# A graph layer on one core: chunk 0 gathered from x, rows centred on TensorE, h scaled on GpSimd between two chunks

### What is the reference?

```python
# n = 12,500 nodes of 64 channels; 212,500 edges sorted by dst, 32 edge channels; 2 heads of 64
h  = maximum(layernorm(x), 0)
hn = layernorm(h, ln1_g, ln1_b)
q, k, v = hn @ Wq + bq, hn @ Wk + bk, hn @ Wv + bv
e  = edge_attr @ We
alpha = sum(q[dst] * (k[src] + e), -1) / sqrt(64)      # per edge and head
a  = softmax of alpha over the edges of one dst
agg = segment_sum(a * (v[src] + e), dst)
out = agg @ Wp + bp + h
out = out + gelu(layernorm(out, ln2_g, ln2_b) @ W1 + b1) @ W2 + b2
return x + out
```

### Which lines change?

The first chunk's source rows are gathered raw from x, into the second half of `z`, as soon as its indices are turned, and are normalised in place in the first half. TensorE takes the mean off each row: it transposes two rows' tiles at once and multiplies by a matrix I - 1/C; ScalarE writes the square and the positive part from PSUM, and the second normalisation needs no first scaling. GpSimd multiplies h by its 1/deviation behind the gathers of chunk 0. Rows lie in blocks of four per partition. The work of stage 1 has one fixed order on each engine, with five parts of x, the edge lists, weights and columns interleaved; the accumulator is zeroed in pieces during chunk 0 of the edge phase, by ScalarE and VectorE. The row of ones in `hnT` comes by DMA. All DMAs of stage 1 are issued by SyncE.

```diff
-PARTS, PT = 4, 25
+LN_PARTS = ((0, 16), (16, 40), (40, 64), (64, 88), (88, 100))
+GROUP = 8
+TG = -(-NT // GROUP)
+ZG = K // GROUP
+ZP = K // 2
 FULL_P = 112
...
-            for p in range(PARTS):
-                node_dma(sp, xs[:, p * PT:(p + 1) * PT, :], x_v[:, p * PT:(p + 1) * PT, :], x_in[p])
-
...
+        def sync_1(sp, attrs, loads):
+            sp.dma_start(src_0i, src[0:K * T].rearrange("(k e) -> k e", e=T)).then_inc(src0_in, 16)
+            for p in range(NPARTS):
...
+            def table_store(p):
+                sp.wait_ge(hn_ok, p + 1)
+                node_dma(sp, table_v[:, quads_of(p), :], quads(hn, p), table_out)
...
+            table_store(0)
+            sp.wait_ge(pad_out, 48)
+            sp.wait_ge(rows_out, 16)
+            loads(0, 0, 0)
+            loads(1, 1, 0)
+            sp.wait_ge(ids_c, 8)
+            sp.dma_start(src_cols, src_t).then_inc(src_out, 16)
+            table_store(1)
...
+            sp.wait_ge(rel_done, 4)
+            sp.dma_start(rel_cols, rel_t).then_inc(rel_out, 16)
...
+        def gpsimd_h(pool):
+
+            for p, (first, end) in enumerate(LN_PARTS):
+                cut = slice(first, end)
+                pool.wait_ge(inv_ok, p + 1)
+                nc.gpsimd.tensor_tensor(xs[:, cut, :], xs[:, cut, :],
+                                        stat[0:NP, 4, cut].unsqueeze(2).broadcast_to([NP, end - first, C]), ALU.mult)\
+                  .then_inc(h_ready, 1)
...
-            dve.wait_ge(edges_in, 96)
-            nc.vector.tensor_copy(dst_f, dst_i).then_inc(ids_f, 1)
-            nc.vector.tensor_copy(src_f, src_i).then_inc(ids_f, 1)
...
+            def centre_x(g):
+
+                pe.wait_ge(xT_copied, g + 1)
+                if g >= 2:
+                    pe.wait_ge(cen_read, 2 * (g - 1))
+                n, rows_ = (min(GROUP, NT - g * GROUP), NP) if g < TG else (GROUP, P)
+                for i in range(n // 2):
+                    last = nc.tensor.matmul(cen_ps[g % 2][0:rows_, i * P:(i + 1) * P], xT[g % 2][:, i * rows_:(i + 1) * rows_],
+                                            less_mean, start=True, stop=True)
...
+            pe.wait_ge(idx_in[0], 16)
+            turn_list(0)
+            turn_list(1)
+            for g in range(6, 10):
+                centre_x(g)
+                turn_x(g + 2)
+            turn_list(2)
+            turn_list(3)
+            turn_hn(0)
+            turn_list(4)
+            turn_list(5)
+            turn_hn(1)
+            turn_list(6)
+            turn_list(7)
+            centre_x(10)
+            centre_x(11)
+            turn_x(12)
...
+            for q in range(6, 20):
+                turn_hn(q)
+            bases(0)
+            bases(1)
+            for q in range(20, 24):
+                turn_hn(q)
+            bases(2)
+            bases(3)
+            turn_hn(24)
...
+            def centred(g):
+
+                act.wait_ge(cen_ready, g + 1)
+                if g < TG:
+                    first, n = g * GROUP, min(GROUP, NT - g * GROUP)
+                    frm = cen_ps[g % 2][0:NP, 0:n * C].rearrange("p (t c) -> p t c", c=C)
+                    square, positive = sq[:, first:first + n, :], xs[:, first:first + n, :]
+                else:
+                    first = (g - TG) * GROUP
+                    frm = cen_ps[g % 2][:, :].rearrange("p (t c) -> p t c", c=C)
+                    square, positive = zsq[:, first:first + GROUP, :], z[:, first:first + GROUP, 0:C]
+                nc.scalar.activation(square, frm, ACT.Square).then_inc(cen_read, 1)
+                nc.scalar.activation(positive, frm, ACT.Relu).then_inc(cen_read, 1)
...
+            def columns(q):
+                act.wait_ge(hn_t, q + 1)
+                nc.scalar.activation(hnT[0:C, q * OT * NP:(q + 1) * OT * NP].rearrange("c (p t) -> c p t", t=OT),
+                                     hn_ps[q % 2][0:C, 0:OT * NP].rearrange("c (t p) -> c p t", p=NP), ACT.Copy).then_inc(hn_c, 1)
...
+                _, mg, _, _, positive, to = tiles_of(p)
+                nc.vector.scalar_tensor_tensor(to, spread_of(mg, to), -1.0 / C, positive, ALU.mult, ALU.add).then_inc(gc_ready, 1)
...
+                    nc.vector.reciprocal(both, both).then_inc(inv_ok, 1)
+                    dve.wait_ge(inv_ok, p + 1)
+                    nc.vector.tensor_tensor(to, to, spread_of(stat[0:NP, 3, first:end], to), ALU.mult).then_inc(hn_ok, 1)
...
+            variance(0)
+            mean(0)
+            centre(0)
+            variance_again(0)
+            dve.wait_ge(dst_in, 48)
+            nc.vector.tensor_copy(dst_f, dst_i).then_inc(ids_f, 1)
+            dve.wait_ge(src_in, 48)
+            nc.vector.tensor_copy(src_f, src_i).then_inc(ids_f, 1)
+            scale(0)
+            mean(1)
+            variance(1)
+            centre(1)
+            mean(2)
+            variance(2)
+            variance_again(1)
...
+            variance_again(2)
+            first_ids()
+            scale(2)
+            mean(3)
+            variance(3)
+            mean(4)
+            centre(3)
+            variance(4)
+            mean(5)
+            variance_again(3)
+            centre(4)
+            scale(3)
+            variance_again(4)
+            variance(5)
+            scale(4)
+            centre(5)
+            mean(6)
+            nc.vector.memset(z[:, K:2 * K, Z - 1:Z], 1.0).then_inc(z_ones, 1)
+            dve.wait_ge(w_pe, 6)
+            link(nc.vector.tensor_scalar(w1[:, :], w1[:, :], cols[:, 2:3], None, ALU.mult))
+            last_reach()
+            variance_again(5)
+            variance(6)
+            scale(5)
...
+        ACT_ZERO = ((0, 3200), (3200, 6400), (hn_at + 3200, at), (at, H * NW))
+        DVE_ZERO = ((sq_at, sq_at + 3200), (sq_at + 3200, hn_at), (hn_at, hn_at + 3200))
...
+            if i == 3:
+                act.wait_ge(src_out, 16)
+                act.wait_ge(rows_out, 16)
+                act.wait_ge(rel_out, 16)
+                act.wait_ge(meta_in[0], 64)
+                act.wait_ge(meta_in[1], 64)
+            first, end = ACT_ZERO[i]
+            nc.scalar.memzero(arena[0:Z, first:end]).then_inc(acc_zero, 1)
...
+                    if isinstance(c, int) and c == 0 and b < len(ACT_ZERO):
+                        act_zero(act, b)
...
+                    if not sums and b < len(DVE_ZERO):
+                        dve_zero(dve, b)
...
-                pool.wait_ge(table_out, PARTS * 64)
-                pool.wait_ge(ids_t, 8)
-                pool.wait_ge(lists_out, 64)
...
+                def gather_raw():
+
+                    pool.wait_ge(idx_in[0], 16)
+                    for k in range(K):
+                        pool.indirect_dma_start(z_raw[:, k * C:(k + 1) * C], None, x,
+                                                bass.IndirectOffsetOnAxis(ap=idx[:, 0, k:k + 1], axis=0))\
+                            .then_inc(gathered[slot(0, k // G)], 16)
...
-                gather(0, 0, 0)
+                gather_raw()
+                gpsimd_h(pool)
+                pool.wait_ge(table_out, len(LN_PARTS) * 32)
+                pool.wait_ge(z_ones, 2)
                 gather(1, 1, 0)
                 over_chunks(pool, 2, gather, CHUNKS)
...
-                for q in range(NT // OT):
-                    if q >= 4:
-                        pe.wait_ge(hn_c, q - 3)
-                    for t in range(OT):
-                        last = nc.tensor.transpose(hn_ps[q % 4][0:C, t * NP:(t + 1) * NP], hn[:, q * OT + t, :], ident[0:NP, 0:NP])
-                    last.then_inc(hn_t, 1)
...
-                    columns(q)
...
-                nc.vector.memset(arena[0:Z, 0:hn_at], 0.0).then_inc(acc_zero, 1)
-                nc.vector.memset(arena[0:Z, hn_to:H * NW], 0.0).then_inc(acc_zero, 1)
```

More of the change, by code:

```diff
@@ L187, in gnn_kernel, with blocks_of, quads, quads_of @@
         zt_ps, uw_ps, sc_ps, ag_ps, sn_ps = banks[0:2], banks[2], banks[3:5], banks[5:7], banks[7]
-        hn_ps = banks[0:2] + banks[6:8]
+        xT_ps, cen_ps, hn_ps, list_ps = banks[0:2], banks[2:4], banks[4:6], banks[6:8]
         wexp = sn_ps[:, 3 * P:3 * P + H * K].rearrange("p (h k) -> p h k", h=H)
[L191 to L194, removed]
+        def blocks_of(v):
+            return v.rearrange("(q p i) c -> p q (i c)", p=NP, i=OT)
+        x_v, table_v, h_v = blocks_of(x), blocks_of(table), blocks_of(h_rows)
+        def quads(v, p):
+            first, end = LN_PARTS[p]
+            return v[:, first:end, :].rearrange("p (q i) c -> p q (i c)", i=OT)
+        def quads_of(p):
+            first, end = LN_PARTS[p]
+            return slice(first // OT, end // OT)
         def node_dma(eng, to, frm, signal):
@@ L199, in node_dma @@
             eng.dma_start(to[FULL_P:NP], frm[FULL_P:NP]).then_inc(signal, 16)
-        x_in = [sem(f"x_in{p}") for p in range(PARTS)]
-        edges_in = sem("edges_in")
+        x_in = [sem(f"x_in{p}") for p in range(len(LN_PARTS))]
+        src0_in, src0_f, src0_t = sem("src0_in"), sem("src0_f"), sem("src0_t")
```

(231 more changed lines are left out.)

524 lines of the change are left out of this document (286 added, 238 removed).

### What did one profiled run look like?

How to read it: one execution, slowest core, us unless ns; L and a number is a source line. 1 busy time by engine, 2 the same in 40 slices (tenths; PEclk the granted TensorE clock), 3 DMA queues, 4 the chain that set the end, 5 groups by cost and what they waited for, 6 DMA issues and landing times.

```text
span 2231.6 us, 39812 instructions
## 1 busy us (share of the span) xinstructions
PE 1735.2 (78%) x10651; PEld 1582.2 (71%) x10651; DVE 1219.9 (55%) x3802; ACT 648.0 (29%) x1133; POOL 1608.6 (72%) x1686
## 2 busy tenths in 40 slices
PE   1278888878878878787887887878878888788775
PEld 0167777767768767777786776877868778677674
DVE  5855455465564555556546555555554555555553
ACT  2242133233232232223323233232332322322322
POOL 3477777777777777777777777777777777777770
PEclk9967566585676667657557566666666656776575
DMA  5422222222222222222222222222222222222210
GB/s 148 138 39 48 43 46 46 46 49 46 43 47 46 45 47 48 45 46 45 46 45 50 46 45 47 46 48 46 45 46 48 48 45 44 48 48 48 43 41 9
DMA packets 320997, 111.16 MB, mean 50 GB/s; under 512 B 263515, under 2 KB 292470, under 8 KB 320850
## 3 DMA queue, kind: packets, MB, share of 16 engines
q1 hardware_dynamic: 259442, 49.85, 11.7%
q0 software_dynamic: 53248, 54.63, 10.9%
q10 hardware_dynamic: 8160, 5.33, 0.9%
HBM read 96.66 MB, written 13.01 MB: 49 GB/s over the span
## 4 chain that ended last, share of the span: by engine, by line
POOL 55%; issue 22%; PE 12%; DVE 7%; ACT 1%; ACTq 1%; DMA 1%; POOLq 1%; DVEq 0%
POOL z L1098 55%; PE bank L741 3%; PE bank L752 3%; PE bank L723 2%; ACT node_room L1223 1%; PE bank L588 1%; DVE prod L936 1%; DMA z<-table,idx 1%; DVE acc L929 1%; DVE acc L424 1%; ACTq L264 0%; DVE stat L418 0%; PE bank L604 0%; PE bank L599 0%; PE bank L707 0%
## 5 line engine op out<-in xcount | busy, mean ns | idle before, releaser
L1098 POOL DMA_INDIRECT z<-table,idx x1664 | 1577.2, 948 | 512.6 <-issue 503.8
L741 PE MATMUL bank<-uwin,zT 97*128 (+1 forms) x3328 | 540.3, 330 | 0.3
L741 PEld LDWEIGHTS bank<-uwin,zT 97*128 97x128 f32 x3328 | 520.3, 246 | 5.7 <-issue 1.8
L752 PEld LDWEIGHTS bank<-wmat,z 128*97 128x97 f32 x3328 | 461.2, 234 | 61.6 <-issue 46.7
L752 PE MATMUL bank<-wmat,z 128*97 128x64 f32 x3328 | 465.1, 315 | 49.4 <-DVE wmat L920 33.8
L723 PE MATMUL bank<-ident,z 128*97 128x128 f32 x1664 | 344.8, 374 | 103.4 <-DMA z<-table,idx 94.4
L723 PEld LDWEIGHTS bank<-ident,z 128*97 128x97 f32 x1664 | 296.1, 240 | 117.8 <-DMA z<-table,idx 101.1
L929 DVE TENSOR_TENSOR acc<-acc,bank 97x64 f32 x832 | 184.9, 222 | 347.2 <-PE bank L752 230.9
L847 ACT ACTIVATE zT<-bank 97x512 f32<-97x512 f32 x416 | 240.7, 596 | 198.9 <-PE bank L723 190.0
L844 ACT ACTIVATE uwin<-bank 97x192 f32<-97x192 f32 x208 | 68.0, 327 | 724.0 <-PE bank L707 722.2
L936 DVE TENSOR_TENSOR prod<-bank,picks 128x512 f32<-128x512 f32 x208 | 143.8, 691 | 164.0 <-PE bank L741 164.0
(11 more groups left out here) (158 smaller groups left out, 1337.6 us busy)
## 6 DMA issues: line engine op xcount, KB each, us to landing
z<-table,idx POOLq DMA_INDIRECT x1664
z<-in_edge_attr SPq DMA_DIRECT2D x207, 128.0 KB, 2.6
hb<-h_rows SPq DMA_DIRECT2D x50, 62.5 KB
xb<-in_x SPq DMA_DIRECT2D x50, 62.5 KB
out<-stat SPq DMA_DIRECT2D x50, 62.5 KB
acc<-in_x SPq DMA_DIRECT2D x4, 700.0 KB
h_rows<-acc SPq DMA_DIRECT2D x4, 700.0 KB
table<-acc SPq DMA_DIRECT2D x4, 700.0 KB
```

What stands on the lines that cost most here:

```text
L741: last = nc.tensor.matmul(sc_ps[b % SB][:, t * H * W:(t + 1) * H * W], zT[:, b % 2, t * T:(t + 1) * T], cut[w], start=True, stop=True)
L752: last = nc.tensor.matmul(ag_ps[b % AB][0:Z, w * H * W:(w + 1) * H * W], z[:, par * K + b * BT + t, :], wmat[:, b % 2, t * H * W:(t + 1) * ...
L1098: pool.indirect_dma_start(z[:, par * K + k, 0:C], None, table, bass.IndirectOffsetOnAxis(ap=idx[:, par, k:k + 1], axis=0))\
```

### How fast was the old version?

| what | value |
|---|---|
| median of 3 runs | 2231.04 us (2230.65 to 2232.09) |
| profiled execution: time, span | 2233.57 us, 2231.6 us |
| TensorE busy | 1735.2 us (78%) |
| TensorE weight load busy | 1582.2 us (71%) |
| VectorE busy | 1219.9 us (55%) |
| ScalarE busy | 648.0 us (29%) |
| GpSimd busy | 1608.6 us (72%) |
| chain of waits, by engine | GpSimd 55%, issue 22%, TensorE 12%, VectorE 7% |
| mean granted TensorE clock | 0.67 of full |

### Did it help?

New time over old: 0.9849, so faster.

The changed kernel takes 2197.51 us (median of 4 runs, 2196.04 to 2199.69), against 2231.32 us (4 runs, 2230.65 to 2232.09) of the kernel before: a ratio of 0.9849, 95% interval 0.9835 to 0.9863, or 33.8 us less.

A forecast was written before the change was run, and what follows sets the result against it. GpSimd's gather train was taken to bound the kernel, its start set by TensorE's first sums of chunk 0. Edge phase near 102 us plus 2 for zeroing put gather 64 near 141, 32 us saved: 2,199 us, range 2,182 to 2,217.

The forecast's parts named there:

- GpSimd ends last; only the start of its train can move: GpSimd's 1,664 gathers need 2,081 us without later hold-ups; the kernel ends some 57 us behind the last gather.
- The table is stored at about 80 us: Stage 1's table, stored at about 80 us, would let gather 64 start at 120 instead of 173.41.
- TensorE's path will bind, and its wait will hide the rest of the table's gain: Gather 64 overwrites chunk 0's tiles, so waits for its first sums, previously ending at 170.96, 2.4 us ahead of it.
- The raw gather of chunk 0: With chunk 0 read from x, only 1,632 gathers wait for the table.
- Work starts some 15 to 20 us earlier: Stage 1 starts with x's first part, 15 to 20 us earlier; VectorE had stood 23.3 us waiting for edge lists.
- Part of the columns is done among the normalisation: hnT's columns, 19.00 us for 21 of 25 behind everything else before, would partly run among stage 1's normalisation.
- Edge phase at about 102 us, 2 us for the zeroing in chunk 0, gather 64 near 141: First edge matmul at about 102 us, 2 us later for the moved zeroing; gather 64 near 141, 32 us saved.
- VectorE 48 us of passes beside some 30 of small work; ScalarE about as much: Before the edge phase, VectorE's five passes over x and chunk 0 take 48 us, small work some 30; ScalarE about as much.
- The way to the other side: Three engines' fixed interleaving stalls, TensorE at its lower clock, edge phase near 143 us, kernel 2,240 us; chance of slower 0.04.

### Why was the prediction right?

The prediction was 2,199 us in a range of 2,182 to 2,217; measured were 2197.51. The main cause of the outcome: the edge phase starts 34.7 us earlier (99.66 instead of 134.33 us), so TensorE's sums that free chunk 0's room come earlier, so GpSimd's saturated train of gathers from chunk 2 on (its first is gather 64) starts 35.6 us earlier (137.78 instead of 173.41), and the end follows it (span 37.4 us shorter, median 33.8). In eight kernels (before, changed and six variants of the changed one) the time from gather 64 to the end stayed within 2054.4 to 2058.9 us, while gather 64's start ranged over 35.6 us.

- **GpSimd ends last; only the start of its train can move.** Right. After the change a gather and its gap still cost 0.947 + 0.30 us, and nothing holds the train up behind gather 64.
- **The table is stored at about 80 us.** About right: the first gather from the table starts at 80.96 us (before, at 91.76). It waited last for VectorE's row of ones at 80.09, so the table may have been there a little sooner.
- **TensorE's path will bind, and its wait will hide the rest of the table's gain.** Right, and it is the step that mattered. Gather 64 waits 16.88 us for TensorE's first sums. With the gathers of chunk 1 delayed by 11.67 us and nothing else changed, the kernel took 2198.42 us, 0.9 us more. A count of the table's path alone (40 us for the 32 gathers, 10.8 for the earlier table) would have forecast 51 us.
- **The raw gather of chunk 0.** It is needed though part of it goes unused. With chunk 0 taken from the table again and its normalisation in place left out, the kernel took 2210.56 us: 13.1 us of the gain are gone, since then gather 64 is bound by GpSimd at 156.41 us, although the edge phase started at 91.42.
- **Work starts some 15 to 20 us earlier.** It depends on the engine: the first work on rows, TensorE's, starts at 5.54 instead of 25.22 us (19.7 earlier), VectorE's first reduction at 13.65 (11.6 earlier), since a transpose, a matmul and two evictions now stand ahead of it. With TensorE held until the edge lists landed, the edge phase began 16.1 us later and the kernel took 2212.62 us (+15.1); that put the first reduction at 35.77, 10.6 us later than before the change. So the size agrees in part by luck.
- **Part of the columns is done among the normalisation.** Right, and given no size of its own. With all columns put behind the rest the kernel took 2210.27 us (+12.8). Both edits together gave 2227.3 us (+29.8), 4.6 us below the kernel before on the same chip. So for the changed kernel the earlier start and the interleaved columns are worth nearly the whole gain, and they add up. It is not shown that they would give it in the old layout: with both edits the first reduction came 8.9 us later than before the change and the edge phase still 5.3 us earlier.
- **Edge phase at about 102 us, 2 us for the zeroing in chunk 0, gather 64 near 141.** Measured 99.66, 0.7 and 137.78: gather 64 was 3.2 us too late in the sum, which ends so near the measured time (1.5 us) because the median fell by 33.8 us and not by the 35.6 that gather 64 moved in the profiled executions. The zeroing is nearly free where it stands; all of it put ahead of the edge phase cost 10.2 us (2207.7 us).
- **VectorE 48 us of passes beside some 30 of small work; ScalarE about as much.** The passes were about right, the small work was not, and ScalarE was mis-sized. Before the edge phase VectorE is busy for 73.08 us: 50.6 in the five passes, where the sum had 48, and 22.4 in the rest, where it had some 30, of which some 6.6 are two waits for GpSimd told below. ScalarE is busy for only 57.32. A part of that may be a row the prediction did not use: a column group cost ScalarE 1118 ns before the change, when it read PSUM in order and wrote single elements 100 apart, and 575 ns after it, when it reads with a step and writes runs of four. It did no harm to the time, since VectorE's sum, the larger one, was near: 78 against 73.08, with 26.5 us of waits beside it where 78 and 102 leave 24.
- **The way to the other side** (the fixed order stalls, TensorE is at its lower clock, the edge phase starts near 143 us and the kernel takes 2,240). It did not come. TensorE's granted clock did fall in stage 1, to 0.61 in the slice from 40 to 60 us, but TensorE had waits to give: it was busy for 72.09 of 99.60 us.

What is not settled: what centring on TensorE is worth by itself. Its share lies, with the lighter column copies, the weight products inside stage 1 and the dropped round trip of `rel_cols`, in the 4.6 us that are left when the two large pieces are undone. These are made of larger terms of either sign. One is seen in the traces: the 25 columns, put behind everything else, took 18.3 us in the new layout (92.59 to 110.89) and 23.7 us before the change (105.10 to 128.78). Another has the other sign: with both pieces undone the first reduction came 8.9 us later than before the change.

### What carries over to other kernels?

When a saturated engine ends last, look for the first place where it depends on the others, and list every path to it with its slack: the change is worth the smaller of the gains, and here the second path was only 2.4 us behind the first. A buffer's reuse is such a path as much as the data's arrival. Then look for waits on the binding path that other work can fill: columns among the normalisation and zeroing inside the first step were worth 12.8 and 10.2 us here. What cheaper single operations gave was not measured by itself.

### What did the runs show of the hardware?

In these traces a VectorE instruction with two inputs waited until GpSimd's product had ended. Timeline of GpSimd and then of VectorE in the changed kernel, where h is scaled on GpSimd (the first row holds two products, of 125x1024 and of 125x1536):

```profile
49.21 4.62 POOL L357 TENSOR_TENSOR acc<-acc,stat 125x1024 f32<-125x1024 f32 x2
```

```profile
48.48 0.14 DVE L738 TENSOR_SCALAR fwd<-fwd 1x1 f32<-1x1 f32 x1
48.66 5.18 DVE L739 TENSOR_TENSOR fwd<-fwd 1x1 f32<-1x1 f32 x1
53.88 1.01 DVE L740 TENSOR_TENSOR acc<-acc 1x832 f32<-1x832 f32 x1
```

A product of one element by one element took 5.18 us and ended at 53.84, as the two GpSimd products did (49.21 + 4.62 = 53.83). With TensorE held until the edge lists had landed, GpSimd was idle at that point and the same instruction took 0.15 us:

```profile
70.66 0.15 DVE L741 TENSOR_TENSOR fwd<-fwd 1x1 f32<-1x1 f32 x1
```

Near the end of stage 1 a centring of chunk 0 took 2.50 us where its like took 1.22, and a 125 x 12 update 1.75 us, each beside a GpSimd product. The three cost VectorE about 5.0 + 1.3 + 1.6 = 7.9 us, so the scaling of h on GpSimd isn't free; no run here took it away. Which instruction is caught hangs on about 1 us: with all zeroing ahead of the edge phase the one-element product took 0.15 us, and the product of 125x1536 behind it, 1.76 us elsewhere, took 9.28 us beside three GpSimd products that ended at 57.82. That may be the 1.3 us by which its edge phase started later. A reduction, with one input, was not held up: the one at 57.09 us of the changed kernel took its usual 1.75 us beside the GpSimd product of 55.46 to 59.79. The Trainium skill, in the table of "GPSIMD Engine Reference" on the engine's properties, says that GpSimd shares its SBUF interfaces with VectorE, with contention for instructions that have two SBUF inputs; these rows agree, and show that here even an instruction of one element waited for the end of GpSimd's products.

The granted clock of TensorE was 1.00 of full (2.4 GHz) in the first 20 us of both kernels, and 0.50, the lower level of 1.2 GHz, from 134 to 171 us before the change and 0.51 from 99.6 to 137 after it, with TensorE busy for 31.84 of 36.70 and 31.65 of 37.40 us. In the kernel before, the engine had not run at all in those first 20 us. The rows, two before the change and then two after it (the granted clock stands ahead of the last two numbers):

```profile
0.00:20.00 20.00, 0.00 (x0) 0.00 (x0) 0.00 (x0) 0.00 (x0) 12.61 (x16) 1.00 0.98 227
134.30:171.00 36.70, 31.84 (x152) 29.71 (x153) 19.48 (x38) 9.23 (x18) 27.55 (x31) 0.50 0.13 28
```

```profile
0.00:20.00 20.00, 10.32 (x58) 9.39 (x58) 6.59 (x15) 9.14 (x16) 14.46 (x29) 1.00 0.98 219
99.60:137.00 37.40, 31.65 (x152) 29.36 (x153) 21.88 (x39) 21.39 (x22) 16.12 (x18) 0.51 0.10 20
```

"TensorE: Matmul & The Clock Gate" of the Trainium skill, in Part 1, has it that "the default state is throttled, and activity releases the throttle". By that rule the clock would be low at the start and high in the dense stretch; these rows show the opposite, and for this kernel the measurement decides.
